# Two weight packs, fewer warming matmuls, and the small tasks of a two-layer attention kernel dealt out anew

## The diff under test

- The weights for queries, keys and values go from the first pack into one of their own, loaded behind it; the whole is the same number of bytes.
- 12 warming matmuls in place of 22, and the 15 filling matmuls between the first projections are gone.
- The inverse deviations of layer 0's input are computed by GpSimd (add, then power of -0.5) in place of a square root on ScalarE and a reciprocal on VectorE. ScalarE then needs no square-root table, and its table of Exp is loaded at the start.
- Projections before the loop and extras inside it have a new order. Keys are made one slot of four heads at a time, in eight tasks, in place of four tasks of two slots. Statistics and normalisation of sequences 2 and 3, and the casts of the integer weights, move into the loop. The second half of the gate net's work runs on VectorE in the step of its matmul.

```diff
-WARM_UP = 22
+WARM_UP = 12
-        RP_BANK = (4, 5, MISC, MISC)
-        QV_BANK = (2, 3, 2, MISC)
-        QU_BANK = (4, MISC, MISC, MISC)
-        X_TURN, V_BANK = (MISC, 6, MISC, MISC), (6, 6, MISC, MISC)
-        K_BANK = ((5, MISC), (MISC, MISC))
+        RP_BANK = (4, 5, 6, MISC)
+        QV_BANK = (2, 3, 4, MISC)
+        QU_BANK = (5, 6, MISC, MISC)
+        X_TURN, V_BANK = (MISC, 6, MISC, MISC), (6, MISC, MISC, MISC)
+        K_BANK = ((3, MISC, MISC, MISC), (MISC, MISC, MISC, MISC))
...
             sp.dma_start(wa[:, :], pack_a).then_inc(in_wa, 16)
+            sp.dma_start(ww[:, :], pack_w).then_inc(in_ww, 16)
...
+            def own_inverse():
+                pool.wait_ge(S["own_aggr"], TILES + 1)
+                done(pool.tensor_tensor(rstd_o[:, :], mv_o[:, :, 1], eps_col[:, :].to_broadcast([P, TILES + 1]), ALU.add))
+                pool.tensor_tensor(rstd_o[:, :], rstd_o[:, :], minus_half[:, :].to_broadcast([P, TILES + 1]), ALU.pow).then_inc(S["own_rstd"], 1)
+            def inverse(b):
+                pool.wait_ge(S["x_aggr"], CHUNKS * (b + 1))
+                t = slice(CHUNKS * b, CHUNKS * (b + 1))
+                done(pool.tensor_tensor(rstd[:, t], mv[:, t, 1], eps_col[:, :].to_broadcast([P, CHUNKS]), ALU.add))
+                pool.tensor_tensor(rstd[:, t], rstd[:, t], minus_half[:, :].to_broadcast([P, CHUNKS]), ALU.pow).then_inc(S["x_rstd"], 1)
...
 (GpSimd ahead of its loop)
+            own_inverse()
             space_weights(0, WQ)
             space_weights(1, WK)
             double_queries()
+            inverse(0)
             normed(0)
+            inverse(1)
             clear_values(1)
             one_columns(1)
-            normed(2)
-            normed(3)
-            casts()
...
 (ScalarE ahead of its loop)
             raw_out(0)
-            deviations(1)
+            normed(1)
+            xT_out(0)
             raw_out(1)
-            normed(1)
+            xT_out(1)
             raw_out(2)
-            xT_out(0)
-            raw_out(3)
-            xT_out(1)
-            raw_out(4)
-            deviations(2)
-            raw_out(5)
             k_out(0, 0)
-            deviations(3)
+            for u in range(3, AHEAD):
+                raw_out(u)
             act.activation(ffn_tokens[0], own_turned, ACT.Copy).then_inc(S["x_high"], 1)
-            raw_out(6)
-
-            act.activation(table_try[:, :], eps_col[:, :], ACT.Exp)
...
 (TensorE ahead of its loop)
             make_rp(0)
-            fill(4, WARM)
+            make_rp(1)
...
-            fill(2, WARM)
+            make_rp(2)
             pe.wait_ge(S["own_evac"], 2)
             make_qv(0)
-            make_rp(1)
-            fill(3, WARM)
+            make_qv(1)
...
             raw(0)
-            make_qv(1)
+            turn_x(0)
             raw(1)
-            fill(4, WARM)
-            turn_x(0)
+            pe.wait_ge(S["rp_out"], 3)
+            make_qv(2)
+            turn_x(1)
             raw(2)
-            fill(2, WARM)
-            turn_x(1)
-            raw(3)
-            pe.wait_ge(S["xT_out"], 1)
-            make_rp(2)
-            raw(4)
-            pe.wait_ge(S["rp_out"], 2)
+            make_qu(0)
+            pe.wait_ge(S["qv_out"], 2)
             make_k(0, 0)
-            raw(5)
-            make_qu(0)
-            pe.wait_ge(S["qv_out"], 1)
-            make_qv(2)
-            raw(6)
+            for u in range(3, AHEAD):
+                raw(u)
...
-STEP_RP, STEP_QV = 1, 2
-STEP_QU = (3, 6, 9)
-STEP_K = 4
-STEP_X = ((2, 7), (3, 10))
-STEP_V = ((0, 0), (1, 2), (2, 8), (3, 11))
-STEP_K1 = (12, 13)
-STEP_GATE = (14, 16, 18)
-STEP_DOWN = 20
+STEP_RP, STEP_QV = 0, 1
+STEP_QU = (1, 5, 9)
+STEP_K = ((0, 1, 2), (0, 2, 6), (0, 3, 10), (1, 0, 13), (1, 1, 17), (1, 2, 20), (1, 3, 21))
+STEP_SPREAD = ((2, 0), (3, 1))
+STEP_NORM = ((2, 2), (3, 4))
+STEP_CAST = 6
+STEP_X = ((2, 7), (3, 11))
+STEP_V = ((0, 3), (1, 4), (2, 8), (3, 12))
+STEP_GATE = (14, 15, 16)
+STEP_DOWN = 19
```

More of the change, by code:

```diff
@@ L52 @@
 T_LAG, V_LAG = 2, 3
-WARM_UP = 22
-WR, WQ, WK, WV, IDENT, UB = 0, 2 * D, 3 * D, 4 * D, 5 * D, 6 * D
+WARM_UP = 12
+WR, IDENT, UB = 0, 2 * D, 3 * D
+WQ, WK, WV = 0, D, 2 * D
 VB = UB + SLOTS
@@ L96, in wave_tables, with build @@
     return table.astype(np.float32), cover
-def build(nc, x_own, x_all, pack_a, pack_b, pack_c, waves, cover, w_int, out):
+def build(nc, x_own, x_all, pack_a, pack_w, pack_b, pack_c, waves, cover, w_int, out):
     ctx = ExitStack()
@@ L111, in build @@
         wa = sb("wa", [P, A_COLS])
+        ww = sb("ww", [P, 3 * D])
         wb = sb("wb", [P, B_COLS])
@@ L212, in build @@
         TURN1 = ps[:, 0, HALF:HALF + P], ps[:, TURN[0], 0:P]
-        OWN_TURN, WARM = 7, 6
-        RP_BANK = (4, 5, MISC, MISC)
-        QV_BANK = (2, 3, 2, MISC)
-        QU_BANK = (4, MISC, MISC, MISC)
-        X_TURN, V_BANK = (MISC, 6, MISC, MISC), (6, 6, MISC, MISC)
-        K_BANK = ((5, MISC), (MISC, MISC))
+        OWN_TURN, WARM = 7, 7
+        RP_BANK = (4, 5, 6, MISC)
[3 more added lines that the diff above has]
+        K_BANK = ((3, MISC, MISC, MISC), (MISC, MISC, MISC, MISC))
+        in_ww = sem("in_ww")
         in_wa, in_xo, in_int, in_wb, in_bias = (sem(n) for n in ("in_wa", "in_xo", "in_int", "in_wb", "in_bias"))
@@ L231, in build @@
             "eps_set", "spaced_zero", "spaced_set", "twice_set", "v_zero", "ones_set",
-            "own_stat", "own_aggr", "own_sd", "own_rstd", "own_xn", "own_turned", "own_evac",
-            "x_stat", "x_aggr", "x_sd", "x_rstd", "x_offset", "x_turned", "xT_out",
+            "own_stat", "own_aggr", "own_rstd", "own_xn", "own_turned", "own_evac",
+            "x_stat", "x_aggr", "x_rstd", "x_offset", "x_turned", "xT_out",
             "warm_set", "rp_done", "rp_out", "qv_done", "qv_out", "qu_done", "qu_out",
@@ L336, in space_weights @@
                     pool.wait_ge(S["spaced_zero"], 1)
-                    pool.wait_ge(in_wa, 16)
+                    pool.wait_ge(in_ww, 16)
                 pool.tensor_copy(spaced[:, w, :, DH:].rearrange("c x (h n) -> c x h n", h=PAIR)[:, :, :, 0:DH],
-                                 wa[:, base:base + D].rearrange("c (x h d) -> c x h d", x=PAIRS, h=PAIR)).then_inc(S["spaced_set"], 1)
+                                 ww[:, base:base + D].rearrange("c (x h d) -> c x h d", x=PAIRS, h=PAIR)).then_inc(S["spaced_set"], 1)
             def double_queries():
                 pool.tensor_copy(twice[:, :].rearrange("c (h x d) -> c h x d", h=H, x=2),
-                                 wa[:, WQ:WQ + D].rearrange("c (h d) -> c h d", h=H).unsqueeze(2).to_broadcast([P, H, 2, DH]))\
+                                 ww[:, WQ:WQ + D].rearrange("c (h d) -> c h d", h=H).unsqueeze(2).to_broadcast([P, H, 2, DH]))\
                     .then_inc(S["twice_set"], 1)
@@ L354, in one_columns, with cast_weights, cast_rest @@
                     pool.memset(v_ext[:, t, :, :, at:at + 1], 1.0).then_inc(S["ones_set"], 1)
+            def own_inverse():
[7 more added lines that the diff above has]
+                pool.tensor_tensor(rstd[:, t], rstd[:, t], minus_half[:, :].to_broadcast([P, CHUNKS]), ALU.pow).then_inc(S["x_rstd"], 1)
             def normed(b):
-                pool.wait_ge(S["x_rstd"], b + 1)
                 t = slice(CHUNKS * b, CHUNKS * (b + 1))
                 done(pool.tensor_tensor(xn[:, t, :], x[:, t, :], mv[:, t, 0:1].to_broadcast([P, CHUNKS, D]), ALU.subtract))
+                pool.wait_ge(S["x_rstd"], b + 1)
                 pool.tensor_tensor(xn[:, t, :], xn[:, t, :], rstd[:, t].unsqueeze(2).to_broadcast([P, CHUNKS, D]), ALU.mult)\
                     .then_inc(xn_ready[b], CHUNKS)
-            def casts():
+            def cast_weights():
                 pool.wait_ge(in_int, 16)
                 pool.tensor_copy(w16[:, :], wi[:, 0:2 * HID]).then_inc(S["w_cast"], 1)
+            def cast_rest():
                 pool.tensor_copy(wd[:, :, :].rearrange("p k d -> p (k d)"), wi[:, 2 * HID:]).then_inc(S["w_cast"], 1)
@@ L420, in _ @@
                 shift(u)
+                for b, step in STEP_NORM:
+                    if u == step:
+                        inverse(b)
+                        normed(b)
+                if u == STEP_CAST:
+                    cast_weights()
+                if u == STEP_CAST + 1:
+                    cast_rest()
                 if u == STEP_L1 + 3:
@@ L434, in _ @@
             act.dma_start(cover_sb[:, :], cover).then_inc(in_cover, 16)
[L436 to L439, removed]
             def xT_out(b):
@@ L443, in xT_out, with k_out @@
                 act.activation(xnT[:, b, :], B(X_TURN[b]), ACT.Copy).then_inc(S["xT_out"], 1)
[L445 to L448, removed]
+            def k_out(t, s):
+                act.wait_ge(S["k_done"], SLOTS * t + s + 1)
+                act.activation(keys0[:, t, s, :], B(K_BANK[t][s])[:, 0:SPAN], ACT.Copy).then_inc(S["k_out"], 1)
             def v_out(b):
@@ L466, in _ @@
             act.wait_ge(S["eps_set"], 1)
```

(97 more changed lines are left out.)

9 lines of the change are left out of this document (removed).

## The program it belongs to

```python
xn = layernorm(x)
q, k, v = (heads(xn @ W.T) for W in (Wq, Wk, Wv))
rp = heads(sinusoids @ Wr.T)
BD = rel_shift(einsum('bhid,hjd->bhij', q + v_bias, rp))
AC = einsum('bhid,bhjd->bhij', q + u_bias, k)
s = softmax((AC + BD) / sqrt(8)) @ v
g = silu(ffn_int(xn))
x = x + s * g
xn = layernorm(x)
x = x + layer1_attention(xn) * silu(mixture_of_experts(xn))
```

## The kernel as it stood

| What | Value |
|---|---|
| median of three runs | 123.76 us |
| the profiled execution's own time | 123.61 us |
| its span on the slowest core | 121.7 us |
| TensorE (PE) busy | 107.8 us, 89% |
| VectorE (DVE) busy | 61.7 us, 51% |
| ScalarE (ACT) busy | 63.3 us, 52% |
| GpSimd (POOL) busy | 42.9 us, 35% |
| share of TensorE in the chain that ended last | 74% |
| 22 warming matmuls, busy | 7.5 us |

### One profiled run, no edit

The page is one execution under the profiler, slowest core; times in us unless marked ns, Lnnn a source line. Parts: engine busy times, 40 slices in busy tenths (PEclk is TensorE's granted clock), DMA queues, the critical chain, the costliest instruction groups (busy, mean ns, idle before and its releaser), DMA issues.

```text
span 121.7 us, 2933 instructions; the slowest of 8 cores (121.0 to 121.7 us)
## 1 busy us (share of the span) xinstructions
PE 107.8 (89%) x1080; PEld 62.1 (51%) x1080; DVE 61.7 (51%) x211; ACT 63.3 (52%) x140; POOL 42.9 (35%) x72
## 2 busy tenths in 40 slices
PE   6999999978978999999999899998999996989251
PEld 2334354434545467576564565665555784563140
DVE  0605691064553254633224638566434753689963
ACT  4102276487353558777555767557423645642720
POOL 8221920639722224224212232354323350112740
PEclk9999999999999999999999999999999999985955
DMA  3999974878988778888765799889770000000001
GB/s 119 218 308 254 286 298 159 245 227 232 315 264 267 192 228 227 279 256 250 213 196 185 222 239 322 220 267 298 224 199 25 5 0 0 3 0 5 0 0 43
DMA packets 12497, 22.19 MB, mean 182 GB/s; under 512 B 1217, under 2 KB 3777, under 8 KB 12354
## 3 DMA queue, kind: packets, MB, share of 16 engines
q1 hardware_dynamic: 12194, 21.55, 60.0%
q10 hardware_dynamic: 288, 0.44, 1.3%
HBM read 12.42 MB, written 9.57 MB: 181 GB/s over the span
## 4 chain that ended last, share of the span: by engine, by line
PE 74%; DVE 14%; issue 5%; ACT 5%; POOL 1%; DVEq 0%; ACTq 0%
PE ps L1057 16%; PE ps L1076 11%; PE ps L1090 7%; PE ps L1034 7%; PE ps L934 6%; PE ps L990 6%; PE ps L962 3%; PE ps L1004 3%; DVE s_sb L719 2%; PE ps L997 2%; ACT raw_sb L483 2%; PE ps L972 2%; PE ps L978 2%; DVE attn L912 1%; PE ps L1130 1%
## 5 line engine op out<-in xcount | busy, mean ns | idle before, releaser
L719 DVE CUSTOM_DVE_ANT_0 s_sb<-ps,bd 128x512 f32<-128x512 f32 x32 | 22.1, 690 | 34.8 <-PE ps L1057 34.8
L387 POOL TENSOR_SCALAR s_sb<-s_sb,s_max 128x512 f32<-128x512 f32 x32 | 22.3, 698 | 45.8 <-DVE s_max L719 45.8
L483 ACT ACTIVATE raw_sb<-ps 128x576 f32<-128x576 f32 x32 | 20.8, 651 | 18.3 <-PE ps L1034 17.4
L1057 PE MATMUL ps<-keys,qu 32*128 32x256 f32 x128 | 23.0, 423 | 4.2 <-DVE s_max L719 1.8
L1034 PE MATMUL ps<-rp,qv 32*128 32x288 f32 x128 | 24.3, 453 | 0.2 <-ACT raw_sb L483 0.2
L489 ACT ACTIVATE prob<-ps 128x512 f32<-128x512 f32 x32 | 18.9, 594 | 7.1 <-PE ps L1076 7.1
L1076 PE MATMUL ps<-wa,s_sb 128*128 128x128 f32 x128 | 20.7, 286 | 0.0
L1076 PEld LDWEIGHTS ps<-wa,s_sb 128*128 128x128 f32 x128 | 13.5, 140 | 11.1 <-issue 6.3
L1057 PEld LDWEIGHTS ps<-keys,qu 32*128 32x128 f32 x128 | 10.3, 183 | 12.4 <-issue 5.7
L1034 PEld LDWEIGHTS ps<-rp,qv 32*128 32x128 f32 x128 | 9.8, 183 | 2.7 <-issue 2.1
L1090 PE MATMUL ps<-prob,v_ext 128*32 128x128 f32 x256 | 8.6, 276 | 0.8 <-ACT prob L489 0.8
(11 more groups left out here) (136 smaller groups left out, 142.6 us busy)
## 6 DMA issues: line engine op xcount, KB each, us to landing
windows<-raw_sb SPq DMA_DIRECT2D x32, 288.0 KB, 3.7
bd<-windows SPq DMA_DIRECT2D x32, 256.0 KB, 4.8
wb<-pack_b SPq DMA_DIRECT2D x1, 1316.0 KB, 11.5
x<-x_all SPq DMA_DIRECT2D x4, 256.0 KB, 7.0
wi<-w_int SPq DMA_DIRECT2D x1, 576.0 KB, 11.5
wa<-pack_a SPq DMA_DIRECT2D x1, 392.0 KB, 5.7
wave<-waves ACTq DMA_DIRECT2D x1, 288.0 KB, 3.3
xo<-x_own SPq DMA_DIRECT2D x1, 192.0 KB, 3.1
```

The costliest lines, as they stand in the source:

```text
L387: pool.tensor_scalar(s_sb[:, u % S_RING, :], s_sb[:, u % S_RING, :], -1.0, s_max[:, u % (2 * S_RING):u % (2 * S_RING) + 1], ALU.mult, ALU. ...
L483: act.activation(raw_room(u).rearrange("p (a n) -> p a n", a=2), RAW, ACT.Copy).then_inc(S["raw_out"], 1)
L719: dve.tensor_tensor_reduce(s_sb[:, u % S_RING, :].rearrange("p (f n) -> p f n", f=HALVES), SCORE, bd_room(u).rearrange("p (f n) -> p f n", ...
L1057: ins = pe.matmul(SCORE[:, half, :], qu[at, slot, pair, t * P:(t + 1) * P], keys0[at, t, slot, :], start=True, stop=True)
```

## Measured

The edit cost 2.2% of the run time.

The changed kernel takes 126.53 us, the median of four runs (126.13 to 131.0), beside 123.76 us for the kernel before, whose four runs beside it took 123.66 to 123.77; the ratio is 1.0215, with a 95% interval of 1.0187 to 1.0243. It is slower by some 2.1%. (In some runs, the one of 131.0 us and all five with only the square root put back among them, the cores of one die showed a lower granted clock and took longer in a way that does not depend on the kernel; the ratios leave such runs out.) The profiled execution took 126.38 us, with a span of 124.6 us on its slowest core.

A forecast was written before the change was run, and what follows sets the result against it. It took the kernel as bound first by a chain through inputs, TensorE and ScalarE, then by TensorE with one VectorE wait per step without extra work. Gains of 0.8 + 1.5 = 2.3 us gave 121.5 us, range 119.6 to 124.0.

The forecast's parts named there:

- the rival: Start: without zeros TensorE's clock falls or rises late, half clock for some 5 us, time 125 us; chance of slower 0.18.
- Warming ends at 6.3 us: Start: twelve warming matmuls on TensorE, in place of 22, should end near 6.3 us.
- The weights are there by then: Start: half a first pack should land about when the twelve warming matmuls end, near 6.3 us.
- projections begin 2.3 us sooner: Start: with shorter warming and half a pack landed, the projections begin about 2.3 us sooner.
- Power and serial normalisation take back 0.4 us: Start: the slower power on GpSimd and the serial normalisation cost some 0.4 us of the earlier start.
- First score near 24.8 us: End of the start: the first score matmul comes near 24.8 us, against 26.66 us before.
- 1.4 us more from the early table load: Second step of the loop: loading the Exp table early saves about 1.4 us more.
- 0.8 us up to step 13: Start and early loop: earlier start less VectorE's added work and deferred keys and values, 0.8 us gained by step 13.
- 1.5 us from filled holes: Steps 14 to 22: single key passes of about 0.93 us fill TensorE's waits for the score sum, 1.5 us gained.
- The first two steps: First two loop steps: statistics, query copies and position copy on VectorE make some 6 us for both, against 3.9 before.
- four holes of 0.75 us: Steps 14 to 22: four TensorE waits of about 0.75 us, less half for the gate chain now inside one step.

## Afterwards

### Why the prediction was wrong

The prediction was 121.5 us, between 119.6 and 124.0, with a gain of 2.3 us. Measured were 126.53 us, a loss of 2.8 us (ratio 1.0215).

**The main cause: TensorE's clock.** The sum of the prediction took every matmul of the start at full speed and so put the loss of the clock at nothing; this is the step that failed. It named the other way, a clock that falls for want of zeros, as the strongest way to a slower kernel, and put 125 us on it, outside its own range. This is what happened, and more of it: the rival had priced 5 us at half clock, and it was some 20 us on the slowest core. The 15 matmuls on zeros between the old kernel's first projections and ten of its 22 warming matmuls were work whose result nothing read, but they kept TensorE busy. Without them it waited 1.40 us for the normalised sequence 0 on the slowest core. The waits of 0.75 us for each raw copy come from the new order, which puts raw blocks 3 to 6 in a row; the old one had projections between them and no zeros. On the slowest core the granted clock was down to 0.50 from about 13.5 to 34 us. A raw block then took 1.33 us in place of 0.75. On three of the eight cores the clock was also down between 8 and 12 us, behind a wait for the first weights. The proof is the changed kernel with 18 zeros put into just these waits: granted clock 1.00 on all cores from 12 us to the end of the loop, and 123.91 us, 0.9996 of the kernel before. The opposite proof is the kernel before with 12 warming matmuls and its zeros taken away: 129.44 us, 1.0428. With ten zeros alone, those before the two transpositions, it is 125.69 us: both stretches cost, about 1.5 and 1.2 us. The second of them is the new order's own, since the old order without its zeros stood at 1.00 between 26 and 30 us on six of eight cores, and the changed kernel at 0.50 to 0.55 on all.

The Trainium skill, "TensorE: Matmul & The Clock Gate", section "Part 1: The HAM clock gate", says that the slow level is the default and that activity releases it; the runs agree, with 126.53 us without and 123.91 us with useless activity in the waits. Its section "HAM oscillation — how this bites in real kernels" describes a loop that waits for loads between short bursts and starts each burst cold. The waits there are of several microseconds; those between the raw blocks here were only 0.75 us, behind 0.75 us of work, and the clock fell to half on all eight cores all the same.

**Warming ends at 6.3 us: right. The weights are there by then: wrong on most cores.** The forecast had projections begin 2.3 us sooner, with 12 warming matmuls ended and half a pack landed by then. Warming ended at 6.47 us on the slowest core. The smaller first pack of 200 KB landed 5.4 to 7.1 us after its issue over the eight cores, 6.0 us at the median, against 5.7 to 7.3 and 6.7 us for the old one of 392 KB: half the bytes saved 0.7 us, and seven of the eight cores still waited for it. Over the eight cores of the changed kernel the first projection started at 6.62 to 8.29 us, where the old kernel's 22 warming matmuls let it start at 7.77 to 8.64; that is 1.2 us sooner at the median. The long warming had hidden how unevenly the first loads land. Since the slowest core gives the time, the 2.3 us of the forecast were to be had only on the best cores.

**Power and serial normalisation take back 0.4 us: too small.** GpSimd's power took 0.88 us for the own rows and 1.01 us for four columns, against 0.30 and 0.17 us for square root and reciprocal together with a hop between engines. VectorE waited 1.27 us for the own rows' inverse deviation, before it could start the rest; it had waited 0.36 us. The statistics of sequence 0 began at a median of 9.3 us with the 18 zeros in the waits, and before at 9.55: of 2.3 us, 0.25 had arrived there. With square root and reciprocal put back beside these zeros, the way from there to the first score took 16.5 to 16.6 us in place of 17.2 (16.8 in the kernel before), so the power for the two sequences alone costs 0.5 to 0.7 us of it; but the time was 123.85 us, not to be told from the 123.91 us with the power.

**First score near 24.8 us, and 1.4 us more from the early table load: both too much.** With the 18 zeros in the waits the first score came at 25.8 to 27.3 us, before at 25.8 to 26.7. The second transposition was 0.8 us earlier on the median core (17.2 against 18.0 us), but from there the new order needs 9.25 us to the first score on most cores and the old one 8.34. In the new order four raw blocks in a row stand behind the keys, each with its copy; that this row of copies is the reason is argued from the order and was not tested. The early table load did its part: from step 0 to step 1 it takes 1.75 us in place of 2.21, a gain of 0.45, not 1.4. The load had lain partly in a wait. The Trainium skill, "ScalarE: Activation LUTs", section "What ACT_TABLE_LOAD costs", has 1283 ns for the load itself, and the trace agrees with its 1.28 us; what it cost here was a third of that.

**The loop: right in direction, smaller than summed.** The forecast had 0.8 us up to step 13, start and deferred work included, and 1.5 us from filled holes behind it. With the 18 zeros the median core started step 14 3.2 us sooner than before, and step 23 only 1.3 us sooner. The holes were filled: no score waited for VectorE behind a key pass. Between the starts of steps 14 and 23 the changed kernel needs 21.19 us and the old one 19.29, because three key passes of 1.02 us that were done by step 13 now lie there; of their 3.06 us the stretch shows 1.9, so that the holes took up about 1.2. That this is near the 1.5 of the forecast is luck: it took four holes of 0.75 us, where TensorE stood idle for 0.19 to 0.30 us in each and 1.0 us in all, and halved the sum for another reason. Nor were the passes free there: by leaving the steps before 14 they moved their cost behind it. From step 1 to step 23 the gain with the zeros is 0.3 to 1.3 us over the cores. The first two steps were over-priced: with VectorE's added statistics and copies they took 4.4 us on most cores with the zeros, not 6.

**In sum.** With the 18 zeros, step 23 started at 78.9 to 80.6 us over the eight cores, before at 80.2 to 81.0. The median core gained 1.3 us and the slowest 0.4, and the timed kernel nothing that can be measured. In all eight executions behind its ratio, the slowest core had a mean granted clock of 0.935 to 0.953, lower than the median core's 0.958 to 0.966; the slowest core of the kernel before had 0.956 or more in the runs beside them. In the traced execution this core was down to 0.57 between 8 and 12 us, behind the wait of 2.10 us for the first weights. So single cores still lost the clock; zeros behind the warming, into that wait, were not tried, and that it is the clock and not the late loads themselves that cost them the gain is not shown: another core of that execution kept the clock and had its first score at 27.28 us, this one at 27.31. On the slowest core part of the gain went into a read-back of a raw block, for which the sum of step 1 waited: it stood 6.10 us in the chain, and such reads took 5.0 us at the median of the same core. Raw block 4 was copied out at 23.55 us there, and this read is issued behind it; before it was copied at 21.24. That point is from one trace and was not tested by itself.

### What to carry to other kernels

A matmul on zeros in a wait is not idle work if it holds the clock: before taking one out, ask how busy TensorE is without it in the next few waits, and price the start twice, at either level of the clock. A new order needs the same question, since it can make waits that had been filled with other work. If a start is to be made leaner, keep or move the zeros into the waits that are left, and judge warming by the slowest core, since a long warming also hides loads that land unevenly. Where every term of a forecast rests on the full clock, the chance of losing it belongs in the sum and in the range.

### What the runs showed of the hardware that was not expected

- No single wait had to be long. On the slowest core of the changed kernel the granted clock fell from 1.00 to 0.50 behind one of 1.40 us; on core 7 behind three rounds of 0.75 us work and 0.74 to 0.84 us wait.
- Once down it could stay down under full load: on the slowest core of the changed kernel TensorE was busy for 6.00 of 6.00 us between 14 and 20 us (a matmul that waits in the pipeline counts as busy), and the granted clock was 0.50 throughout, and still 0.50 until 34 us. On core 7 of the same execution it came back at about 11.3 us, after TensorE had been busy without a wait since 7.54 us.
- Behind only 12 warming matmuls, waits of 1.86 to 2.19 us for the first weights took the clock on three cores of the changed kernel as early as 8 to 9.3 us. With ten zeros ahead of the two transpositions one core kept it behind a wait of 2.10 us, and with 22 warming matmuls no core lost it there.
- Ten more warming matmuls at the start made the kernel 1.4 us slower (127.96 against 126.53 us) and did not save the clock.
- Half the bytes in the first weight pack landed only 0.7 us sooner at the median of the cores (6.0 against 6.7 us after issue), and over the cores the first projection started up to 1.7 us apart.
- GpSimd's power of a column block of four took 1.01 us, of three 0.88 us, of one 0.56 us, for 128 partitions each.
